# Column-tiled self attention and a rearranged beginning in a four-layer attention kernel

## The diff under test

- At the beginning GpSimd clears both key stacks, one after the other; before, it cleared the first and ScalarE cleared the second, after the values of batch 0. ScalarE writes the ones in both stacks early.
- ScalarE copies query blocks between the context copies of batch 0, and the sync engine issues the query DMAs that ScalarE issued.
- In the filling period TensorE has 12 M products ahead of the first T of batch 1, instead of 8.
- The statistics of contexts 5, 6 and 7, which VectorE made in one piece after the filling period, are spread over the next three periods, one operation behind each maximum. The loops over batches of GpSimd and VectorE in layer 0 are unrolled for this.
- In self attention, the values are the stationary operand (32 columns each), and four heads go to four column groups of TensorE's array; the output comes out with features on partitions (8 of each 32 are used), so it isn't transposed. The sums come from four products with a block of ones, replicated over the partitions, and the reciprocal is taken of 128x224 numbers per batch. The value bias is added to the values by two more products. The projection has four blocks of padded weights and is made for two batches at a time, in step with the batches.

```diff
-    ("L2_W_qkv", 1, 384), ("L2_W_proj", 1, 128), ("L2_W_qc", 1, 128), ("L2_W_kvc", 1, 256),
+    ("L2_W_qkv", 1, 384), ("L2_W_proj", 4, 128), ("L2_W_qc", 1, 128), ("L2_W_kvc", 1, 256),
     ("L2_W_cproj", 1, 128), ("L2_W_mlp1", 1, 512), ("L2_W_mlp2", 4, 128),
-    ("L3_qkv_w", 1, 384), ("L3_sa_proj_w", 1, 128), ("L3_q_w", 1, 128), ("L3_kv_w", 1, 256),
+    ("L3_qkv_w", 1, 384), ("L3_sa_proj_w", 4, 128), ("L3_q_w", 1, 128), ("L3_kv_w", 1, 256),
     ("L3_ca_proj_w", 1, 128), ("L3_fc1_w", 1, 512), ("L3_fc2_w", 4, 128),
...
-def later_periods(body, eng, after_first=None):
-
-    body(None, None, (0, 0, 0), (1, 1, 0))
-    if after_first:
-        after_first()
-    body(None, (0, 0, 0), (1, 1, 0), (2, 0, 1))
-    with eng.Fori(0, (B - 4) // 2) as j:
+def later_periods(body, eng, unrolled=False):
+
+    def two(j):
         body((2 * j, 0, j), (2 * j + 1, 1, j), (2 * j + 2, 0, j + 1), (2 * j + 3, 1, j + 1))
         body((2 * j + 1, 1, j), (2 * j + 2, 0, j + 1), (2 * j + 3, 1, j + 1), (2 * j + 4, 0, j + 2))
+
+    body(None, None, (0, 0, 0), (1, 1, 0))
+    body(None, (0, 0, 0), (1, 1, 0), (2, 0, 1))
+    if unrolled:
+        for j in range((B - 4) // 2):
+            two(j)
+    else:
+        with eng.Fori(0, (B - 4) // 2) as j:
+            two(j)
...
                 self.lead = lead
                 if modulated:
-                    fill = [*mm[0:8], "T0", *mm[8:10], "T1", *mm[10:12], "T2", "K0", *mm[12:16], "K1", *mm[16:20], "K2",
-                            *mm[20:24], "V0", "V1", "MTa", "MTb", "V2"]
+                    fill = [*mm[0:12], "T0", *mm[12:14], "T1", *mm[14:16], "T2", *mm[16:18], "K0", *mm[18:20], "K1",
+                            *mm[20:22], "K2", *mm[22:24], "V0", "V1", "MTa", "MTb", "V2"]
                 else:
...
+                            beside()
             def sync_load(self, sp):
...
+                self.banks = [oacc_ps[:, :], ring_ps[:, 1, :]]
+
+            def outputs(self, n, part):
+
+                cols = OWN_ROWS * LQ
+                return self.banks[n % 2][:, part * cols:(part + 1) * cols].rearrange("p (a q) -> p a q", q=LQ)
+
+            def tensor(self, pe, x_ready, meanwhile, meanwhile_read, project):
                 s = self.s
                 for b in range(B):
                     last = pe.matmul(score_ps[0:LQ, 0, b // 4, (b % 4) * D:(b % 4 + 1) * D], by_batch(xh_t)[:, b, :],
-                                     self.wval, start=True, stop=True)
+                                     self.wval, start=(b % 4 == 0), stop=False, skip_group_check=True)
+                for i in range(2):
+                    last = pe.matmul(score_ps[0:LQ, 0, i, :].rearrange("p (b k) -> p b k", b=4),
+                                     self.bval.broadcast_to([D, LQ]),
+                                     ident[:, :].unsqueeze(1).broadcast_to([D, 4, D]), start=False, stop=True,
+                                     skip_group_check=True)
                 last.then_inc(s["values_made"], 1)
                 x_ready(pe)
                 meanwhile(0)
...
                                          queries(p, n), start=True, stop=True)
                     last.then_inc(s["scores"], 1)
-                def pair(i, more):
-                    pe.wait_ge(s["normed"], i + 1)
-                    for r in range(2):
-                        pe.wait_ge(s["probs"], 2 * i + r + 1)
-                        for h in range(NH):
-                            last = pe.matmul(oacc_ps[0:LQ, (r * NH + h) * OW:(r * NH + h + 1) * OW],
-                                             prob_sb[0:LQ, r, h * LQ:(h + 1) * LQ], own_val[:, 2 * i + r, h, :],
-                                             start=True, stop=True)
-                        last.then_inc(s["attended"], 1)
-                    if more:
...
-                    pe.wait_ge(s["finished"], i + 1)
-                    for r in range(2):
-                        last = pe.transpose(ring_ps[:, 1, r * LQ:(r + 1) * LQ], own_out[:, r, :], ident[0:LQ, 0:LQ])
-                    last.then_inc(s["turned"], 1)
+                def attend(n):
+
+                    r = n % 2
+                    if n >= 2:
+                        pe.wait_ge(s["finished"], n - 1)
+                    pe.wait_ge(s["probs"], n + 1)
+                    probs = prob_sb[0:LQ, r, :].rearrange("p (a t q) -> p a t q", t=4, q=LQ)
+                    for a in range(OWN_ROWS):
+                        for t in range(4):
+                            at = n * D + (4 * a + t) * HD
+                            pe.matmul(self.outputs(n, 0)[t * GW:(t + 1) * GW, a, :], own_val[:, at:at + GW],
+                                      probs[:, a, t, :], start=True, stop=True, skip_group_check=True)
+                    for t in range(4):
+                        last = pe.matmul(self.outputs(n, 1)[t * GW:(t + 1) * GW, :, :], own_val[:, B * D:B * D + GW],
+                                         probs[:, :, t, :], start=True, stop=True, skip_group_check=True)
+                    last.then_inc(s["attended"], 1)
                 pe.wait_ge(s["shifts_in"], 1)
                 meanwhile(2)
...
                 pe.wait_ge(s["shifts_placed"], 16)
                 for r in range(2):
                     scores(r, r)
-                for i in range(B // 2):
-                    pair(i, i < B // 2 - 1)
+                for n in range(B):
+                    attend(n)
+                    if n + 2 < B:
+                        scores(n + 2, n % 2)
+                    if n >= 3 and n % 2:
+                        pe.wait_ge(s["finished"], n - 1)
+                        project(pe, (n - 3) // 2)
+                pe.wait_ge(s["finished"], B)
+                project(pe, B // 2 - 1)
             def scalar(self, act, meanwhile):
                 s = self.s
                 act.wait_ge(s["values_made"], 1)
                 for i in range(2):
...
-                    dve.reciprocal(own_rec[:, :, :], ps[:, :, :, HD]).then_inc(s["sums"], 1)
-                    dve.wait_ge(s["sums"], i + 1)
-                    dve.tensor_tensor(own_out[:, :, :].rearrange("q r (h k) -> q r h k", k=HD), ps[:, :, :, 0:HD],
-                                      own_rec[:, :, :].unsqueeze(3).broadcast_to([LQ, 2, NH, HD]),
-                                      ALU.mult).then_inc(s["normed"], 1)
-                    dve.wait_ge(s["turned"], i + 1)
-                    dve.tensor_scalar(o_t[:, bass.ds(i * 2 * LQ, 2 * LQ)], ring_ps[:, 1, 0:2 * LQ], self.bval, None,
-                                      ALU.add).then_inc(s["finished"], 1)
+                sums = T(6)[:, 0:OWN_ROWS * LQ].rearrange("p (a q) -> p a q", q=LQ)
+                for n in range(B):
+                    dve.wait_ge(s["attended"], n + 1)
+                    if n:
+                        dve.wait_ge(s["finished"], n)
+                    dve.reciprocal(sums, self.outputs(n, 1)).then_inc(s["sums"], 1)
+                    dve.wait_ge(s["sums"], n + 1)
+                    dve.tensor_tensor(own_o[:, :, n * LQ:(n + 1) * LQ], self.outputs(n, 0), sums, ALU.mult)\
+                        .then_inc(s["finished"], 1)
             def gpsimd(self, pool, rows_free, earlier):
                 s = self.s
...
+        def project(l):
+
+            def product(pe, i):
+                cols = slice(2 * i * LQ, 2 * (i + 1) * LQ)
+                for a in range(OWN_ROWS):
+                    last = pe.matmul(d_mid[l].ps("proj")[:, cols], w(NAMES[l]["proj"], a), own_o[:, a, cols],
+                                     start=(a == 0), stop=(a == OWN_ROWS - 1))
+                if i == B // 2 - 1:
+                    d_mid[l].pe.done(last, "proj")
+            return product
+
         def own_pe(d, pe, l, x_ready):
             d.ln_pe(pe, "own", x_ready, waits=6)
...
+            a0.sync_batch(sp, None, (0, 0, 0), lambda: stack_queries(sp, queries_ready(d0), a0.qstacked, (2,)))
             sp.wait_ge(stats_done, STATS_AT[2] + 1)
             load_context(sp, stats_buffer(7), 7, stats_loaded[7])
-            sp.wait_ge(keys_cleared, 3)
+            sp.wait_ge(keys_cleared, 2)
             a0.sync_later(sp)
             w1 = W_AT["L1_Wq"][0]
...
+            for u in range(2):
+                pool.memset(kstack[:, u, :, :].bitcast(F32), 0.0).then_inc(buffers_ready, 1)
+            pool.wait_ge(buffers_ready, 2)
             d0.ln_pool(pool, "ln")
             pool.wait_ge(queries_cleared, 1)
             pool.sem_inc(a0.rows_clear, 1)
             a0.first_context("pool", pool)
-            a0.later("pool", pool)
-            pool.memset(own_val[:, :, :, :], 1.0).then_inc(buffers_ready, 1)
+            a0.later("pool", pool, unrolled=True)
+            pool.memset(own_val[:, :], 1.0).then_inc(buffers_ready, 1)
             d1.ln_pool(pool, "ln")
...
+                        lambda i: pe.wait_ge(*a2.after("act", ("T2", "K2", "V2")[i], 0)), project("L2"))
             for l in ("L2", "L3"):
                 d, nm = d_mid[l], NAMES[l]
-                keep_busy(pe, 2)
```

(130 more changed lines are left out.)

10 lines of the change are left out of this document (1 added, 9 removed).

## The program it belongs to

```python
# layer 0: the context is normalised and modulated before its keys and values are made
xkv = _ada_ln(x_kv, t_vec, Wss_kv, bss_kv)           # mean and variance of each of 8 x 1500 context rows
kv = (xkv @ Wkv + bkv).reshape(B, Lkv, 2, nh, dh)
...
# layer 2, self attention: N = 56 tokens, NH = 16 heads, hd = 8
x_norm = modulate(_ln(x), shift_a, scale_a)
qkv = x_norm @ W_qkv + b_qkv
q, k, v = jnp.split(qkv, 3, axis=-1)                  # each (B, N, H) -> (B, NH, N, hd)
attn_w = jax.nn.softmax(jnp.einsum('bhqd,bhkd->bhqk', q, k) * scale, axis=-1)
attn_out = jnp.einsum('bhqk,bhkd->bhqd', attn_w, v)
attn_out = attn_out.transpose(0, 2, 1, 3).reshape(B, N, H)
attn_out = attn_out @ W_proj + b_proj
x = x + gate_a[:, None] * attn_out
```

## Baseline

| quantity | value |
|---|---|
| time, median of 3 runs | 1056.95 us (1056.18 to 1058.56) |
| time of the profiled execution | 1058.8 us |
| span of the profiled execution | 1057.0 us |
| TensorE matmul busy | 920.5 us, 87% |
| VectorE busy | 575.2 us, 54% |
| ScalarE busy | 509.2 us, 48% |
| GpSimd busy | 362.3 us, 34% |
| mean granted TensorE clock | 0.914 |
| share of the chain that ended last: TensorE / VectorE / issue / ScalarE / GpSimd | 58% / 15% / 14% / 6% / 3% |
| ScalarE's clear of the second key stack and its write of the ones (L1608) | 5.21 + 5.20 us |
| six maxima in the filling period (L686) | 3.76 us |
| self attention, layer 2: scores of two batches (L886) | 0.95 us once, 1.51 to 1.68 us later |
| self attention: Exp of two batches (L935) | 1.71 us |
| self attention: multiply of 56x256 by the reciprocals (L957) | 416 ns |
| statistics of one context: 12 BATCH_NORM_STATS2 + 12 BATCH_NORM_AGGREGATE | 2.42 + 0.90 us |

### Its profile

One profiled execution on the slowest core, in us unless ns is written; L12 is line 12 of the kernel. 1 busy time (PEld: TensorE's weight loads), 2 busy tenths in 40 slices (PEclk: granted clock), 3 DMA queues, 4 the chain that ended last, 5 costly groups with the idle time before them and its releaser, 6 DMA issues.

```text
span 1057.0 us, 24684 instructions
## 1 busy us (share of the span) xinstructions
PE 920.5 (87%) x9363; PEld 595.3 (56%) x9363; DVE 575.2 (54%) x1265; ACT 509.2 (48%) x754; POOL 362.3 (34%) x481
## 2 busy tenths in 40 slices
PE   5758999999787897978999999988698899999977
PEld 3435666666554444943666666654494466666653
DVE  7566566667232564135666666615313666666725
ACT  5555666665412114212666666531413366666541
POOL 6654555561000115046655554010312333333000
PEclk9688999999999996666999999999858799999999
DMA  9752443337327204316334333110413544443200
GB/s 261 174 146 60 118 119 103 106 88 244 120 75 205 59 0 124 84 39 160 102 105 111 106 110 88 27 59 1 126 43 95 132 118 118 117 116 88 61 1 9
DMA packets 76824, 106.27 MB, mean 101 GB/s; under 512 B 9370, under 2 KB 70426, under 8 KB 76480
## 3 DMA queue, kind: packets, MB, share of 16 engines
q1 hardware_dynamic: 75152, 102.26, 34.9%
q10 hardware_dynamic: 1584, 2.79, 0.9%
HBM read 41.17 MB, written 0.23 MB: 39 GB/s over the span
## 4 chain that ended last, share of the span: by engine, by line
PE 58%; DVE 15%; issue 14%; ACT 6%; POOL 3%; DMA 2%; SPq 1%; ACTq 0%; POOLq 0%; DVEq 0%
PE oacc_ps L579 10%; PE ring_ps L553 9%; PE score_ps L567 7%; PE ring_ps L537 6%; DVE max_sb L686 6%; PE ring_ps L530 6%; PE oacc_ps L895 4%; PE ring_ps L1173 3%; PE oacc_ps L334 2%; PE ring_ps L543 2%; PE ring_ps L522 2%; ACT key_sb L641 1%; POOL hat_sb L755 1%; DMA prob_sb<-ctx_T 1%; DMA nat_sb<-ctx_nat 1%
## 5 line engine op out<-in xcount | busy, mean ns | idle before, releaser
L686 DVE TENSOR_REDUCE max_sb<-ring_ps 128x1 f32<-128x500 f32 x576 | 356.3, 672 | 175.8 <-PE ring_ps L553 175.8
L659 ACT ACTIVATE prob_sb<-score_ps 125x896 f32<-125x896 f32 x288 | 257.2, 919 | 133.1 <-PE score_ps L567 132.2
L553 PE MATMUL ring_ps<-kstack,qstack 128*128 128x500 bf16 x576 | 204.4, 393 | 24.7 <-DVE max_sb L686 16.8
L764 POOL TENSOR_TENSOR key_sb<-key_sb,part_sb 128x500 f32<-128x500 f32 x72 | 81.9, 1137 | 282.8 <-ACT key_sb L641 282.8
L567 PEld LDWEIGHTS score_ps<-qstack,kstack 128*128 128x128 bf16 (+1 forms) x2304 | 145.4, 102 | 48.8 <-issue 8.1
L567 PE MATMUL score_ps<-qstack,kstack 128*128 128x112 bf16 (+3 forms) x2304 | 167.5, 214 | 2.5 <-ACT qstack L663 2.3
L579 PE MATMUL oacc_ps<-prob_sb,val_sb 125*32 125x168 f32 (+1 forms) x3456 | 140.2, 295 | 12.7 <-ACT prob_sb L659 12.3
L579 PEld LDWEIGHTS oacc_ps<-prob_sb,val_sb 125*32 125x32 f32 x3456 | 98.1, 110 | 51.9 <-ACT prob_sb L659 23.6
L553 PEld LDWEIGHTS ring_ps<-kstack,qstack 128*128 128x128 bf16 (+1 forms) x576 | 52.6, 98 | 111.1 <-issue 59.8
L755 POOL TENSOR_SCALAR hat_sb<-nat_sb,norm_now 125x128 f32<-125x128 f32 x192 | 87.6, 471 | 5.0 <-POOL norm_now L745 5.0
L771 POOL TENSOR_TENSOR part_sb<-key_sb,part_sb 128x500 bf16<-128x500 f32 x72 | 81.7, 1134 | 5.8
(11 more groups left out here) (208 smaller groups left out, 1038.0 us busy)
## 6 DMA issues: line engine op xcount, KB each, us to landing
kstack<-part_sb SPq DMA_DIRECT2D x432, 125.0 KB, 2.4
nat_sb<-ctx_nat SPq DMA_DIRECT2D x22, 672.0 KB
nat_sb<-ctx_T SPq DMA_DIRECT2D x8, 750.0 KB, 4.4
qstack<-qpart_sb SPq DMA_DIRECT2D x24, 224.0 KB, 3.6
w_sb<-ctx_nat SPq DMA_DIRECT2D x5, 672.0 KB
w_sb<-weights SPq DMA_DIRECT2D x1, 3076.5 KB, 12.7
prob_sb<-ctx_T SPq DMA_DIRECT2D x4, 750.0 KB, 7.3
tok<-ctx_nat SPq DMA_DIRECT2D x3, 672.0 KB
```

The source lines that it names most:

```text
L553: last = pe.matmul(ps[:, 0:KB], queries(p, n, D), kstack[:, u, p, j * KB:(j + 1) * KB], start=True, stop=True)
L659: ins = act.activation(dst, score_ps[0:CK, c % 2, :, 0:HALF], ACT.Exp)
L686: ins = dve.tensor_reduce(max_sb[:, p, j:j + 1], ring_ps[:, self.bank[name], 0:KB], AX.X, ALU.max)
L764: ins = pool.tensor_tensor(rest, rest, part_sb[:, 0, cols], ALU.subtract)
```

## Measured

New time over old: 0.9698, so faster.

| | before | after |
|---|---|---|
| time, median | 1056.97 us (1056.18 to 1058.56, 4 runs) | 1024.9 us (1022.76 to 1028.53, 4 runs) |
| ratio of the times | | 0.9698, 95% interval 0.9668 to 0.9729 |
| span of the profiled execution | 1057.0 us | 1022.5 us |
| mean granted TensorE clock | 0.914 | 0.947 |
| TensorE matmul / VectorE busy | 920.5 / 575.2 us | 890.6 / 596.9 us |

What follows compares the result with a forecast made beforehand. The prediction took TensorE's queue to bound the kernel, waiting or working badly in three stretches. It summed 14 us at the beginning and 10 us per self attention layer to 34 us, forecasting 1023 us, range 1011 to 1034.

Steps and rivals of the forecast that it cites:

- TensorE with about 0.97 us of products per batch: Self attention: 20 products per batch, 1792 columns, as many as the cross attention's 24 column-tiled ones, which took 0.97 us.
- VectorE sets the pace with about 2.0 us a batch: Self attention: VectorE needs a 224-column reciprocal, half of 2.95 us, and an estimated 0.4 us multiply; 2.0 us with handovers.
- The gain per layer, 13 us at a high clock and 4 at a low one, taken as 10: Self attention: 31.3 us per layer becomes 16 plus 2 us, or 28 at half clock; 10 us taken, 20 for both.
- The beginning, 14 us: Start through the filling period and the statistics behind it: earlier filling, query DMAs off ScalarE and spread statistics gain 14 us.
- The filling period: Beginning: without ScalarE's clears, 24 maxima at 0.63 us, 15 us from about 44 us; ends near 61 instead of 71.
- 5.1 us more clearing on GpSimd, which delays little: Beginning: GpSimd pays 5.1 us more memset before 11.4 us, where it delays little.
- 4 us from spreading the statistics, less 1 to 2: After the filling: spread statistics hide in VectorE's idle time; transposes await GpSimd; 4 us, less 1 to 2 for later maxima.
- The sum, 34 us and 1023 us: Whole kernel: 14 us from the beginning and 20 us from two self attentions, together 34 us, giving 1023 us.
- The way to slower: Self attention: four column groups' products don't overlap at low clock; about 67 us a layer, 1115 us; chance of slower 0.03.

## Looking back

### Why the prediction was right, and where its steps were not

The main cause of the measured 31.9 us is the self attention of two layers: alone it makes the kernel 24.3 us faster (22.6 to 26.0), and in the traces each of the two stages went from 33.0 and 33.1 us to 21.3 us. The new form needs products of different column groups that overlap: with the same products in another order, one column group after the other, each stage took 31.1 us at a granted clock of 1.00, so 9.75 of the 11.7 us were gone. The new beginning alone gives 5.8 us (4.0 to 7.6). What stays open is how much the old form lost by its clock alone. Its last three pairs of batches ran at a granted clock of 0.50 and took 8.06 us each; the first pair took 5.2 us, with its products at 0.98. Had all four taken 5.2 us, a stage would have been about 8.5 us shorter (an estimate), and no run shows the old form so.

- *TensorE with about 0.97 us of products per batch, like the cross attention's column-tiled ones of equal columns.* Right: 0.91 us. The Trainium skill (TensorE: Matmul & The Clock Gate, Why this matters for your kernels) says to put each output at its own group of 32 PSUM partitions, so that each product lands in a distinct column group, and gives a speedup for it. The runs agree: 0.91 us with neighbours in different groups, 2.7 us one group after the other. What counts is that neighbours in the queue differ, not only that four groups are used.
- *VectorE sets the pace with about 2.0 us a batch, half of the 2.95 us reciprocal and a multiply.* Right: 1.56 + 0.39 us, 2.09 us a batch with handovers. With a copy in place of the reciprocal, which leaves out the division, the kernel took 1015.2 us instead of 1024.9. The Trainium skill (TensorEngine Tiling (Array Packing), PSUM Bottleneck) warns that tiling speeds up TensorE but not what empties PSUM; here the limit moved in that way, from 6.11 us of products per pair on TensorE to 2.09 us per batch on VectorE.
- *The gain per layer, 13 us at a high clock and 4 at a low one, taken as 10.* Mis-sized on the low side: 11.6 and 11.8 us. The doubt was the clock, and it came out high: 0.95 and 0.93 over the stage, where it was 0.59 before. From the first product to the projected result, 18 us were predicted for the high clock and 19.8 came (415.54 to 435.32). Of the 1.8 us, about 1 is the last projection, which waited 2.1 us for VectorE and then ran at 0.50 (2.05 us against 1.10 for the others).
- *The beginning, 14 us.* This is the term that missed. It measured 10.6 us in one pair of traces, 7.0 us in the mean of eight traces, and 5.8 us timed alone.
  - *The filling period (maxima of the first batch, keys and values of the second) at VectorE's pace, so that it ends near 61 us instead of 71, once ScalarE no longer clears a key stack in it.* It ended at 61.9 us in this trace and between 61.9 and 64.9 us in five, against 69.9 to 70.5 us with the old beginning in three: 6.6 us earlier in the mean, not 10. The 24 maxima kept VectorE busy for 14.7 us, as predicted (15), but from the first maximum to the last the period took 18.2 us (43.32 to 61.52), and 19.6 us where the clock was 0.64, where it also began 1.6 us later (44.92). In the 18.2 us VectorE waited 3.5 us for TensorE, all behind the fourteenth maximum. There the pace was the round of a transposed context (T) or a key product (K) on TensorE, ScalarE's copy and the next T or K, with only two maxima beside each. The prediction had no term for that round beyond 2 us (15 us from 44 give 59, not 61), and none for the clock.
  - *5.1 us more clearing on GpSimd, which delays little.* Right: its next operation came 0.4 us later (11.45 against 11.03 us).
  - *4 us from spreading the statistics, less 1 to 2.* The sign was right and the size a little high. Putting them back in one piece cost 2.7 us in the period behind the filling and gave 1.0 back in the three periods behind it: 1.7 us in the trace; timed, the kernel took 1027.2 instead of 1024.9 us, with intervals that overlap. That the transposes would then wait for GpSimd's normalised context was foreseen and seen (3.93 + 1.07 + 0.62 us).
- *The sum, 34 us and 1023 us, against 31.9 us and 1024.9 us.* Inside the range, and closer than its parts: the beginning was taken 8 us too high (14 against 5.8) and the two self attentions 4 us too low (20 against 24.3). That they offset each other is luck.
- *The way to slower, products that don't overlap at a low clock.* Neither happened. Forced by the order of the products, the lack of overlap alone made the kernel 18.5 us slower than the change as made, still 13 us faster than before, as the clock stayed high.

### What to carry to other kernels

When several small products can go to different column groups, put neighbours of the queue in different groups; the order alone was worth 2.7 against 0.91 us a batch here. Before counting on it, cost the engine that empties PSUM in the new layout: a sum replicated over all partitions so that nothing has to be transposed made VectorE take 1.56 us of reciprocal a batch, and that became the limit. Don't take a long wait as its price: look for what becomes ready right behind it (here an 8.4 us wait for statistics was worth 1.7 us). And don't size a term of a few microseconds from one pair of traces where the same code moves by as much from run to run: here they gave 10.6 us for a part that was worth 5.8.

### What the runs showed of the hardware that was not expected

- In the old self attention TensorE stayed at a granted clock of 0.50 for 23 us in which it counted as busy for 22.74, with products of 9 columns and 56x56 weights; wide bf16 products of 512 columns between them, one to sixteen records, left it at 0.50 and cost 0.64 us each. With products of 56 and 224 columns and a busy share of 17.25 in 22 us it was 0.95, and with the same products in the slower order, busy 29.39 in 31 us, it was 1.00.
- The same instructions of the filling period (38 to 60 us) ran at granted clocks between 0.64 and 0.94 in five executions, and its end moved with that from 64.9 to 61.9 us.
- A reciprocal costs VectorE 1.56 us on 128x224 numbers from PSUM, a copy or a multiply of the same shape 0.39 us.
